# Attention and quantised feed-forward layer: the down products behind both arms of TensorE's program, and no fillers between the up and the down products

**Trace summary.** One profiled execution on the slowest core, in us unless ns is written; L12 is line 12 of the kernel. 1 busy time (PEld: TensorE's weight loads), 2 busy tenths in 40 slices (PEclk: granted clock), 3 DMA queues, 4 the chain that ended last, 5 costly groups with the idle time before them and its releaser, 6 DMA issues.

```text
span 278.5 us, 7465 instructions
## 1 busy us (share of the span) xinstructions
PE 262.0 (94%) x2228; PEld 211.2 (76%) x2228; DVE 232.6 (84%) x970; ACT 225.6 (81%) x779; POOL 203.8 (73%) x398
## 2 busy tenths in 40 slices
PE   6799988999999999999999999999999999988891
PEld 5468876888888888888888888888888877872541
DVE  6989977898789888988898889787977787869992
ACT  2678968998899888988898889898888899358571
POOL 6388767988798879887988798877887785214521
PEclk9999999999999999999999999999999999999997
DMA  4728000000000000000000000000000020000005
GB/s 127 195 73 236 1 2 1 2 4 0 4 0 5 0 4 0 2 1 4 0 2 2 4 0 2 0 5 0 2 0 5 28 54 1 2 4 2 0 1 155
DMA packets 12141, 6.48 MB, mean 23 GB/s; under 512 B 1646, under 2 KB 11971, under 8 KB 12100
## 3 DMA queue, kind: packets, MB, share of 16 engines
q1 hardware_dynamic: 11946, 5.92, 8.0%
q10 hardware_dynamic: 154, 0.07, 0.1%
HBM read 4.88 MB, written 1.07 MB: 21 GB/s over the span
## 4 chain that ended last, share of the span: by engine, by line
PE 78%; DVE 11%; issue 3%; POOL 3%; ACT 2%; DMA 1%; DVEq 0%; POOLq 0%; ACTq 0%
PE bank L1022 16%; PE bank L973 11%; PE front L999 8%; PE back L1065 7%; PE bank L835 7%; PE front L1065 7%; PE back L999 6%; PE bank L853 5%; DVE score L1470 2%; ACT bias L782 2%; PE front L811 1%; PE bank L860 1%; PE bank L980 1%; DVE oT L1460 1%; DVE prob L1659 1%
## 5 line engine op out<-in xcount | busy, mean ns | idle before, releaser
L666 ACT ACTIVATE prob<-score,negmax 128x258 f32<-128x258 f32 (+1 forms) x256 | 113.8, 452 | 16.0 <-DVE negmax L1470 16.0
L503 POOL TENSOR_SCALAR prob<-prob,rrow 128x258 f32<-128x258 f32 x254 | 105.1, 433 | 17.4 <-DVE rrow L1478 13.9
L462 POOL TENSOR_TENSOR rq<-qn,neghalf 128x8 f32<-128x8 f32 x32 | 53.8, 1680 | 2.7
L666 ACT ACTIVATION_READ_ACCUMULATOR prob<-score,negmax 128x1 f32 x256 | 49.5, 193 | 0.0
L1022 PE MATMUL bank<-pT,val 128*64 128x256 f32 x496 | 47.9, 335 | 0.4 <-ACT pT L676 0.4
L1022 PEld LDWEIGHTS bank<-pT,val 128*64 128x64 f32 x496 | 30.3, 136 | 15.7 <-issue 5.4
L1470 DVE CUSTOM_DVE_ANT_0 score<-front,bias 128x258 f32<-128x258 f32 (+1 forms) x128 | 38.0, 353 | 2.7 <-PE front L999 1.8
L1470 DVE CUSTOM_DVE_ANT_0 score<-back,bias 128x258 f32<-128x258 f32 (+1 forms) x128 | 37.3, 347 | 0.0
L973 PE MATMUL bank<-wout,oT 128*128 128x128 f32 x256 | 36.8, 287 | 0.4 <-DVE oT L1460 0.4
L973 PEld LDWEIGHTS bank<-wout,oT 128*128 128x128 f32 x256 | 30.9, 191 | 4.4 <-DVE oT L1460 0.8
L1460 DVE COPY oT<-bank 128x512 f32<-128x512 f32 x32 | 22.1, 689 | 13.5 <-PE bank L1022 13.4
(11 more groups left out here) (236 smaller groups left out, 477.4 us busy)
## 6 DMA issues: line engine op xcount, KB each, us to landing
bias<-relative_table SPq DMA_DIRECT2D x6, 256.0 KB, 5.5
X<-in_x_dram SPq DMA_DIRECT2D x1, 896.0 KB, 5.8
out_dram<-prob SPq DMA_DIRECT2D x3, 256.0 KB, 3.4
prob<-in_L_cond_Wq_dram SPq DMA_DIRECT2D x1, 512.0 KB, 3.7
wout<-in_L_cond_Wout_dram SPq DMA_DIRECT2D x1, 512.0 KB, 5.3
bias<-relative_table SPq DMA_DIRECT2D x4, 128.0 KB, 3.2
out_dram<-prob SPq DMA_DIRECT2D x2, 128.0 KB, 3.6
prob<-in_L_ffn_w_down_dram SPq DMA_DIRECT2D x1, 176.0 KB, 2.5
```

Source lines behind the costliest of these rows:

```text
L462: pool.tensor_tensor(dst, src, neghalf[:, 0:width], ALU.pow).then_inc(done, 1)
L503: pool.tensor_scalar(prob[:, par, h, cols], prob[:, par, h, cols], rrow[:, par, h, t:t + 1], 1.0, ALU.mult, ALU.mult).then_inc(normed, 1)
L666: act.activation(prob[:, par, h, cols], score[:, h % 4, cols], ACT.Exp, scale=-1.0, bias=negmax[:, par, h, t:t + 1], accum_out=rowsum[:, p ...
```

**Old kernel.**

- median of 3 runs: 280.47 us (280.25 to 280.54)
- the profiled execution, its own time: 280.29 us
- its span: 278.5 us
- mean granted clock of TensorE: 0.993
- busy: PE (matmul) / PEld (weight load): 94% / 76%
- busy: DVE / ACT / POOL: 84% / 81% / 73%

**Reference program.**

```python
def _act_fake_quant(x, clip_factor):
    scale = jax.nn.sigmoid(clip_factor) * jnp.max(jnp.abs(x)) / QMAX
    return jnp.clip(_ste_round(x / scale), -QMAX - 1.0, QMAX) * scale

def _L0_ffn_ref(x, clip_x, clip_down, w_gate, w_up, w_down):
    xq = _act_fake_quant(x, clip_x[0])
    gate = jnp.einsum('bsh,ih->bsi', xq, _weight_fake_quant(w_gate))   # 352 columns
    up = jnp.einsum('bsh,ih->bsi', xq, _weight_fake_quant(w_up))
    h = _act_fake_quant(jax.nn.silu(gate) * up, clip_down[0])
    return jnp.einsum('bsi,hi->bsh', h, _weight_fake_quant(w_down))

...
x = x + _L0_ffn_ref(_L0_cond_ref(x, mask, ...), ...)
```

**Patch.** The function `ffn` of TensorE's program becomes two. `gate_and_up` stays at the end of each arm; `down`, from the spreading of the second maximum on, is written once behind both arms. The loop of five waits with five fillers each, which stood between them, is taken out. Nothing is changed on the other engines.

```diff
@@ -1177,7 +1177,7 @@
-            def ffn():
+            def gate_and_up():
 
                 for t in range(2):
                     yT_make(B - 1, t)
@@ -1204,9 +1204,8 @@
                                              skip_group_check=True)
                         last.then_inc(done, 1)
 
-                for n in range(len(TILES) - 5, len(TILES)):
-                    pe.wait_ge(hmax_ready, n)
-                    keep_busy(5, bank[6])
+            def down():
+
                 over_partitions(1)
                 keep_busy(11, bank[6])
                 for n in range(2):
@@ -1268,12 +1267,13 @@
             with pe.If(least == ALL_KEYS):
                 over_groups(lambda s: group(s, False))
                 ending(False)
-                ffn()
+                gate_and_up()
             with pe.Else():
                 pe.wait_ge(mask_ready, 4)
                 over_groups(lambda s: group(s, True))
                 ending(True)
-                ffn()
+                gate_and_up()
+            down()
```

**Outcome.** Change in run time: -0.23%.

| | before | after |
|---|---|---|
| median of 19 runs each | 280.49 us (280.16 to 280.72) | 279.66 us (279.36 to 280.41) |
| ratio after / before | | 0.9977, 95% interval 0.9970 to 0.9983 |
| the profiled execution, its own time | 280.29 us | 280.41 us |
| its span | 278.5 us | 278.6 us |
| mean granted clock of TensorE | 0.993 | 0.983 |

The changed kernel is faster by 0.23%, 0.65 us by the ratio and 0.83 us by the medians. The profiled execution after is the slowest of its kernel; 15 of the 19 runs took 279.88 us or less. It was 0.92 us late when TensorE turned the last normalised tiles (248.61 us instead of 247.69 us), before it reached anything that was changed. At about 6 us, two transposes (L804) already took 0.69 us in it and 0.44 us before. By these lengths TensorE was still at half clock; the profile's clock figure, 1.00 there, does not show it.

A forecast was written before the change was run, and what follows sets the result against it. Behind the gate and up products VectorE was taken to bound the kernel. 280.47 - 0.02 for the fillers + 0.4 for the clock's fall gave 280.85 us, range 280.1 to 282.8.

The forecast's parts named there:

- The fillers are off the path: Between the up products and the spreading product: the 25 fillers end by 263.87; removing them frees at most 0.02 us.
- The jump is hidden: Ahead of the down stage: its code must be reached by a jump, but TensorE has some 4.5 us without other work.
- The clock falls ahead of the down stage: TensorE idles 4.57 us before the spreading product; its clock falls from 1.0 to 0.5, as at the kernel's end.
- The fall costs 0.4 us: Down stage: slower fillers delay down products, mostly absorbed by ScalarE's casts; 0.4 us mixes early and late clock return.
- The fillers were forecast to take 4.4 us: Before the down products: the 17 remaining fillers take 4.4 us at half clock instead of 2.2, ending near 268.6.
- the forecast's idea that the cost goes by how late the clock comes back: Down products: some 0.3 us late if the clock is back by then; end 2 to 3 us later if it stays half.
- The sum, 280.47 - 0.02 + 0.4: Whole kernel: time before, less the freed path, plus the clock's cost, giving 280.85 us.
- Its faster side, 279.7 us: Reductions and spreading product undisturbed by less code and fewer fillers; down stage starts 0.8 us sooner; chance of faster 0.12.

**Why the prediction was wrong.**

The prediction was 280.85 us, slower; measured were 279.66 us, faster by 0.23% (ratio 0.9977, 0.9970 to 0.9983). The cause of the gain is at the very end of the program, where the prediction looked at nothing but the clock. In the kernel before, TensorE's program ended with a jump over its second arm, which held it for 3.96 us from 272.6 us on. With the jump a packet of 16 KB of code came in from 274.2 us on, 0.93 us long, while all DMA engines were storing the output. The last stores landed 3.6 us after their issue instead of 2.7 to 3.1 us, and from VectorE's last addition to the end it was 4.99 us instead of 3.99. With the down stage written once behind both arms the jump lies ahead of it and no code packet comes in during the stores. This was shown by putting the fetch back: with a jump over 400 unused products behind the down stage, the changed kernel took 280.44 us and was level with the kernel before (ratio 1.0000); with a jump over 2, for which no code packet came, it took 279.75 us. By the medians the fetch alone costs 0.69 us, by the two traces 0.9.

Point by point:

- **The fillers are off the path, and taking them out frees at most 0.02 us: right.** With only the fillers taken out the kernel took 280.50 us against 280.46, the fall of the clock included.
- **The jump is hidden, as TensorE has some 4.5 us without other work: right, but only for both parts of the change together.** The jump held TensorE from 259.3 us for 3.45 us, and the product that spreads the maximum was due at 264.84. The prediction did not see that the removed fillers are what makes that room. With the split made and the fillers kept, TensorE was held from 263.2 us for 3.73 us, the spreading product started at 266.95 instead of 263.90, and the kernel took 282.34 us, ratio 1.0072. The slack that counts is from the jump to the first need of the code behind it, and fillers that wait for VectorE keep a program from running ahead.
- **The clock falls ahead of the down stage: right.** It fell to half about 2.2 us after the last up product and the 17 fillers left took 225 ns each instead of 130. The Trainium skill's page "TensorE: Matmul & The Clock Gate", section "Part 1: The HAM clock gate", has the throttled level as the default that activity releases; by that page the fall was to be expected, and the trace agrees, with 1.00 up to 262 us, 0.50 from 262.5 and 1.00 again from 269.5.
- **The fall costs 0.4 us: mis-sized, by 0.24 us in the changed kernel's trace.** From the maximum to the last addition it shows 9.99 us instead of 9.83, 0.16 us, nearly all of it up to ScalarE's first cast (2.05 us from the maximum instead of 1.89). ScalarE's eight casts took 4.26 us in both kernels. They pace this stretch, and TensorE worked off its backlog under them. The fillers were forecast to take 4.4 us and took 3.83. The cost is not the same each time: with only the fillers taken out the stretch was 10.22 us, 0.39 more than before, and with the long and the short jump at the end 9.99 and 10.06. The clock was back 4.7 us after the start of the maximum where it cost 0.16, 5.1 us after it where it cost 0.23, and 5.4 us after it where it cost 0.39. That fits the forecast's idea that the cost goes by how late the clock comes back; it rests on three traces.
- **The sum, 280.47 - 0.02 + 0.4: the failed step.** The sum had no term for what the jump did where it stood before, and the runs showed 1.0 us there. The prediction priced the new place of the jump and not the old one. Its faster side, 279.7 us, lies beside the measured time by luck: it was to come from the reductions and the spreading product starting 0.8 us sooner. From the start of the last up product to the maximum it was 4.73 us before and 4.74 after, and from the maximum to the product 0.22 in both. By the traces the sum is 280.47 + 0.16 - 1.0 = 279.63 us.

That one DMA engine is what the stores waited for is an inference and not shown: the stores' tail ran at 22 and 24 GB/s, near a sixteenth of 280, and with a DMA share of 0.08. The Trainium skill's page "DMA: Bandwidth & Descriptors", section "Queues, rings and completion order", says that each DMA engine takes turns between the queues that have work for it, and "Why a DMA increments its semaphore by 16 and not by 1" says that a DMA is complete only when all its engines are. By these rules one late engine makes the store late, and the loss of 1.0 us beside a packet of 0.93 us agrees. TensorE coming late to the common end is not the cause: before, it was through at 276.6 us, and SyncE waited for the stores until 278.1; with the long jump put back it was 276.9 and 278.5.

**What to carry to other kernels.**

Ask of every long jump in an engine's program what is going on when its target is fetched: a jump over an unused arm at the end of a program falls into the output stores. Put common code behind the arms, and let the engine reach the jump early, ahead of the first use of what follows by more than the 3.3 to 4.0 us for which a long jump held TensorE in these traces; fillers or waits ahead of the jump take that room away. A clock that falls can cost little where another engine paces the stretch: 0.16 to 0.39 us in the four traces with such a fall.

**What the runs showed of the hardware.**

- A long jump of TensorE's program, over an arm or over 400 products, held it for 3.34 to 3.96 us in all seven cases; a jump over 2 products took 0.20 us. In the seven cases a 16 KB packet of code started 0.95 to 1.6 us after the jump did and took 0.9 to 1.4 us, and TensorE was free about 1.4 us behind the packet's end. What fills the time ahead of the packet and behind it stays open. The Trainium skill's page "Advanced Engine Details and Errata", section "ISA Cache", gives 16 KB as the cache line for an engine's program, 256 instructions. The packet size agrees, and so does that a jump over 2 products called for no packet while one over 400 did.
- A second packet follows the first 3.1 to 3.5 us later in every case of a long jump. In the kernel before it ran from 277.3 to 278.24 us, beside the last of the stores' tail; nothing is seen to have waited for it.
- The opening, which is the same program in both kernels, varies: two transposes at 6 us took 0.44 us in the profiled execution of the kernel before and 0.69 us in that of the changed kernel, which was 0.92 us late at 248 us. That TensorE was longer at half clock in the second is inferred from such lengths; the profile's clock figure is 1.00 in both.
